# Attention steps reordered: turned columns in the bank of the small scores, queries and keys at the step's end, first maxima ahead of the last sums

## What was changed

On TensorE, the columns of group i+3 are turned into bank SW instead of XV, directly behind the two large scores; the product of queries and keys for group i+3 stands at the end of step i instead of at the start of step i+1; the small scores become a function of their own behind it. The values and the projection move ahead of the turned inverses. On ScalarE, the third copy of probabilities moves ahead of the copy of the inverses, and the columns are copied between two halves of the placement of values, ahead of the last exponentials. On GpSimd, the inverses of a group are spread at the start of the next step. On VectorE, normalising moves from the start of the next step to behind the second sums, and so do the first maxima.

```diff
 # TensorE
+            def scores_beyond(g, p):
+                if not exists(g):
+                    return
+                if exists(g + 1):
+                    pe.wait_ge(s_xt, g + 2)
+
                 wait(pe, s_sub, 3 * g)
...
             def columns(g, p):
-                wait(pe, s_ve, VE * (g - 1))
-                n.turn(pe, g, p, k.half(XV))
+                wait(pe, s_sub, 3 * (g - 1))
+                n.turn(pe, g, p, k.half(SW))
...
             def steps(i, p):
-                queries_keys(i + 2, p)
+                q = 1 - p
                 turn_probs(i, p, 0)
                 turn_probs(i, p, 1)
+                values(i + 1, q)
+                turn_probs(i, p, 2)
+                project(i - 1, q)
                 turn_inverses(i, p)
-                values(i + 1, 1 - p)
-                turn_probs(i, p, 2)
-                project(i - 1, 1 - p)
                 gather(i, p)
...
                 scores(i + 2, p)
+                columns(i + 3, q)
...
-                columns(i + 3, 1 - p)
+                queries_keys(i + 3, q)
+                scores_beyond(i + 2, p)
 # ScalarE
             def steps(i, p):
...
                 copy_probs(i, p, 1)
+                copy_probs(i, p, 2)
                 copy_inverses(i)
-                exps(i + 1, 1 - p, 0)
-                copy_probs(i, p, 2)
+                exps(i + 1, q, 0)
                 place_queries(i + 2, p)
-                exps(i + 1, 1 - p, 1)
+                exps(i + 1, q, 1)
...
-                place_values(i + 1, 1 - p)
-                exps(i + 1, 1 - p, 2)
+                place_values(i + 1, q)
+                columns(i + 3, q)
+                place_values_beyond(i + 1, q)
+                exps(i + 1, q, 2)
...
-                columns(i + 3, 1 - p)
 # GpSimd
             def steps(i, p):
+                spread_inverses(i, p)
                 mask_keys(i + 2, p)
                 n.low(pool, i + 3, 1 - p)
                 n.root(pool, i + 4, p)
-                spread_inverses(i + 1, 1 - p)
 # VectorE
             def steps(i, p):
...
-                normalise(i - 1, q)
                 n.scale(dve, i + 3, q)
-                maxima(i + 1, q, 0)
...
                 sums(i + 1, q, 1)
+                normalise(i, p)
+                maxima(i + 2, p, 0)
                 sums(i + 1, q, 2)
                 inverses(i + 1, q)
```

More of the change, by code:

```diff
@@ L590, in values @@
                 pe.wait_ge(s_xt, g + 1)
+                wait(pe, s_ve, VE * g)
                 for b in range(GB):
@@ L751, in columns @@
                 nc.scalar.activation(xt[:, p, :].rearrange("p (b t) -> p b t", b=GB),
-                                     k.turned(XV), ACT.Copy).then_inc(s_xt, 1)
+                                     k.turned(SW), ACT.Copy).then_inc(s_xt, 1)
             def place_keys(g, p):
@@ L785, in place_values, with place_values_beyond @@
                     nc.scalar.activation(dst[:, :, own], v[0:WIN, :, own], ACT.Copy).then_inc(s_ve, 1)
+            def place_values_beyond(g, p):
+                if not exists(g):
+                    return
                 v = bank[XV][:, 0:GB * D].rearrange("p (i r s f) -> p i r s f", r=2, s=2, f=16)
@@ L823, in steps @@
                 piece = quarter(i)
+                q = 1 - p
                 place_keys(i + 2, p)
                 copy_probs(i, p, 0)
-                n.high_by_scalar(act, i + 3, 1 - p)
+                n.high_by_scalar(act, i + 3, q)
                 copy_probs(i, p, 1)
+                copy_probs(i, p, 2)
                 copy_inverses(i)
-                exps(i + 1, 1 - p, 0)
-                copy_probs(i, p, 2)
+                exps(i + 1, q, 0)
                 place_queries(i + 2, p)
-                exps(i + 1, 1 - p, 1)
+                exps(i + 1, q, 1)
                 if piece:
                     em.bias(act, piece, bank[TA], columns_of_piece(piece))
-                place_values(i + 1, 1 - p)
-                exps(i + 1, 1 - p, 2)
+                place_values(i + 1, q)
+                columns(i + 3, q)
+                place_values_beyond(i + 1, q)
+                exps(i + 1, q, 2)
                 if piece:
                     em.copy(act, piece, bank[TA][:, 128:256], columns_of_piece(piece))
-                columns(i + 3, 1 - p)
                 if isinstance(i, int) and NG - 5 <= i < NG:
```

## The program it belongs to

```python
h = h + _L0_attn_ref(_layernorm(h, axis=-1), qkv_w, qkv_b, proj_w, proj_b)

xp = jnp.pad(x, ((0, 0), (0, pad), (0, 0)))
xw = xp.reshape(Bv, nW, W, Cv)
qkv = xw @ qkv_w + qkv_b
...
attn = jnp.einsum('bwihd,bwjhd->bwhij', q, k) * scale
attn = jax.nn.softmax(attn, axis=-1)
out = jnp.einsum('bwhij,bwjhd->bwihd', attn, v)
out = out.reshape(Bv, nW, W, Cv) @ proj_w + proj_b
```

## The kernel as it stood

| what | value |
|---|---|
| time, median of 3 runs (lowest to highest) | 1101.71 us (1099.12 to 1103.14) |
| the profiled execution's own time | 1099.62 us |
| its span in the profile | 1096.7 us |
| from 200 to 300 us of the span, inside attention: PE busy | 89.39 us |
| the same 100 us: DVE, ACT, POOL busy | 91.27, 85.72, 68.67 us |
| the same 100 us: granted TensorE clock | 1.00 of full speed |
| keys placed (L761) in two successive steps | at 203.23 and 211.82 us |

### Its profile

The page is one execution under the profiler, slowest core; times in us unless marked ns, Lnnn a source line. Parts: engine busy times, 40 slices in busy tenths (PEclk is TensorE's granted clock), DMA queues, the critical chain, the costliest instruction groups (busy, mean ns, idle before and its releaser), DMA issues. The chain is left out here.

```text
span 1096.7 us, 40020 instructions
## 1 busy us (share of the span) xinstructions
PE 967.6 (88%) x12420; PEld 769.7 (70%) x12420; DVE 937.2 (85%) x3456; ACT 759.3 (69%) x1971; POOL 493.0 (45%) x949
## 2 busy tenths in 40 slices
PE   3699888888959999999999999977777699999997
PEld 1366665566647999999999999866666456666664
DVE  1888999899967999999999999879999788888884
ACT  1688888888947777777777777644444377777774
POOL 1656676667613333332332332245555444444542
PEclk9899999999978999999999999989999799999999
DMA  5700000000000000000000000000000000000000
GB/s 204 252 7 7 1 1 0 0 0 0 2 1 2 3 0 0 0 0 0 0 0 0 0 0 1 3 1 0 0 0 0 1 9 16 14 14 16 16 15 19
DMA packets 6724, 16.63 MB, mean 15 GB/s; under 512 B 2631, under 2 KB 5607, under 8 KB 5863
## 3 DMA queue, kind: packets, MB, share of 16 engines
q1 hardware_dynamic: 6080, 15.67, 4.3%
q10 hardware_dynamic: 576, 0.13, 0.1%
HBM read 12.22 MB, written 3.05 MB: 14 GB/s over the span
## 5 line engine op out<-in xcount | busy, mean ns | idle before, releaser
L1312 ACT ACTIVATE e_hidden<-bank,consts 128x372 f32<-128x372 f32 x512 | 262.2, 567 | 65.8 <-PE bank L1223 61.2
L1250 PE MATMUL bank<-e_hidden,consts 128*64 128x186 f32 x2048 | 213.2, 321 | 0.0
L1223 PE MATMUL bank<-e_xt,w_hi 128*64 128x372 f16 x1024 | 174.0, 323 | 0.0
L1223 PE MATMUL bank<-e_xt,w_lo 128*64 128x372 f16 x1024 | 173.6, 323 | 0.0
L1250 PEld LDWEIGHTS bank<-e_hidden,consts 128*64 128x64 f32 x2048 | 152.8, 137 | 1.3
L258 POOL TENSOR_TENSOR var_eps<-variances,eps 93x4 f32<-93x4 f32 x128 | 28.2, 220 | 238.2 <-DVE variances L246 230.6
L262 POOL TENSOR_TENSOR rstd<-var_eps,neghalf 93x4 f32<-93x4 f32 x128 | 129.0, 1008 | 10.0
L313 POOL TENSOR_TENSOR norm_parts<-normed,norm_parts 93x256 f16<-93x256 f32 x128 | 85.9, 671 | 56.3 <-DVE norm_parts L295 54.4
L220 DVE BATCH_NORM_STATS2 stats<-residual 93x6 f32 (+1 forms) x512 | 86.4, 209 | 19.4 <-DMA residual<-tokens 19.1
L862 POOL TENSOR_TENSOR a_kmask<-a_k,consts 128x752 f32<-128x752 f32 x64 | 91.4, 1447 | 3.6 <-ACT a_k L761 3.1
L1356 DVE COPY e_weights<-bank 128x372 f32<-128x372 f32 x128 | 69.3, 542 | 19.3 <-PE bank L1237 15.3
(11 more groups left out here) (224 smaller groups left out, 2802.5 us busy)
## 6 DMA issues: line engine op xcount, KB each, us to landing
pixels<-in_x SPq DMA_DIRECT2D x4, 1536.0 KB, 8.5
out<-residual SPq DMA_DIRECT2D x32, 93.0 KB
residual<-in_txt SPq DMA_DIRECT2D x2, 1232.0 KB
consts<-in_f SPq DMA_DIRECT2D x1, 2418.5 KB, 23.9
consts<-in_f SPq DMA_DIRECT2D x1, 500.5 KB, 3.7
residual<-tokens SPq DMA_DIRECT2D x12, 32.0 KB, 2.1
consts<-in_f SPq DMA_DIRECT2D x1, 376.0 KB, 14.4
residual<-tokens ACTq DMA_DIRECT2D x4, 32.0 KB, 2.9
```

The lines of the kernel that those rows point to most:

```text
L1223: last = nc.tensor.matmul(bank[HB + c % AHEAD][s * D:(s + 1) * D, 0:N], w[:, c * 128 + s * D:c * 128 + (s + 1) * D], xt[:, p, 0:N], start= ...
L1250: last = nc.tensor.matmul(of_pair(YB + j % 2)[s * D:(s + 1) * D, e, :], w2[:, c, :], hid[:, c % RING, s * HALF:(s + 1) * HALF], start=c % ...
L1312: nc.scalar.activation(hid[:, c % RING, :], bank[HB + c % AHEAD][:, 0:N], ACT.Gelu, bias=b1[:, c:c + 1], scale=1.0 / WS0).then_inc(s_g, 1)
```

## Expected

ScalarE's own program was taken to bound the attention step of about 8.6 us. Waits of 1.6 + 1.3 - 0.88, less slack, left 1.75 us over 32 steps: 1102 + 56 = 1158 us; predicted 1157, range 1132 to 1174.

## Timing with the edit

Run time went up by 6.0%.

The changed kernel takes 1166.21 us as the median of 4 runs (1165.73 to 1167.95); the kernel before takes 1100.74 us beside it. The ratio is 1.0596, with a 95% interval of 1.0571 to 1.0620: the change makes the kernel slower by about 65 us.

A forecast was written before the change was run, and what follows sets the result against it.

The forecast's parts named there:

- The change removes the wait of 0.88 us between columns and keys: Attention, ScalarE: copying columns earlier has the product ready when keys are to be placed, worth 0.88 us a step.
- ScalarE will stand 1.6 us for the inverses: Attention: inverses turned behind the projection, which waits for the second probabilities' copy, make ScalarE wait about 1.6 us a step.
- ScalarE will stand 1.3 us for the columns: Attention: columns turned behind both large scores reach ScalarE late, so it waits about 1.3 us a step.
- The waits lie in one loop, so they add: Attention, loop through ScalarE and TensorE: two new waits less the removed one, 1.6 + 1.3 - 0.88 = 2.0 us a step.
- Slack elsewhere gives back 0.2 to 0.3 us a step: Attention: slack, such as the first copy no longer waiting for its turns, returns 0.2 to 0.3, leaving 1.75 us a step.
- The strongest rival: Attention, from the experiments: VectorE's last sums wait for later exponentials, so inverses come late; the projection is irrelevant. No chance given.

## Looking back

### Why the prediction held, and which of its terms did not

The main cause of the slower time is the order of TensorE's work: the turned inverses stand behind the projection, and the projection waits for ScalarE's second copy of probabilities, so that ScalarE, having sent that copy, stands 1.68 us a step until the turned inverses come back. This order alone, put into the kernel before, cost 50 us (1149.96 against 1099.94 us); undoing it alone in the changed kernel gave back 36 us (1130.23 against 1166.21 us).

- **"The change removes the wait of 0.88 us between columns and keys."** So it did: inside attention the trace after has no wait ahead of the keys.
- **"ScalarE will stand 1.6 us for the inverses."** Measured 1.68 us. The chain held link by link: the second copy ended at 183.05 in the trace after, the projection and the six turns followed, the inverses were there at 185.00, and one copy of 0.37 us was all that filled the time.
- **"ScalarE will stand 1.3 us for the columns", since they are turned behind the large scores.** Measured 1.17 us. With the last exponentials moved ahead of the columns to fill this time, the wait fell to 0.40 us and the kernel took 1139.54 us, 27 us less.
- **"The waits lie in one loop, so they add."** Shown: with the turns ahead of the projection again, or the last exponentials ahead of the columns, the changed kernel lost 36 and 27 us, with both moves 73 us, and it then took 1092.81 us. So nothing else in the change (the other bank, the product at the step's end, VectorE's new order) keeps the total above the time before. But the 0.88 us that the change removes brought no shorter step even then: it took 8.62 us, against 8.54 before, with VectorE busy for 8.38 of them.
- **"Slack elsewhere gives back 0.2 to 0.3 us a step."** This is the step that failed. The slack that it named, ScalarE's wait for the first turned probabilities, was only 0.04 us a step in the trace before (0.8 us in 19 steps), so nothing came back; a third wait came instead, of 0.37 us a step on the mean, of ScalarE for VectorE's normed part. VectorE's last sums wait 2.3 us for the last exponentials, which ScalarE now takes behind the columns and the placements, and the normed part stands behind those sums in VectorE's order; with the last exponentials ahead of the columns this wait was gone. The prediction followed the loop through ScalarE and TensorE only. So it had 1.75 us a step where the traces have 2.37, 56 us where the steps grew by 71 us (from the first keys placed to the last, 264.3 us before and 335.5 after); some of this was returned at the end of attention and beyond, and the whole is 65 us. That the forecast, 1157 us, is 9 us off and not more is in part owed to this return, which its sum did not have.

The strongest rival, that late inverses hold ScalarE up and not the projection, was wrong about what binds and right about what comes next: with the turns ahead of the projection TensorE still waited 0.61 us for GpSimd's spread inverses. With both moves TensorE has no such wait from 100 to 246 us, and ScalarE's for the turned inverses fell from 0.46 to 0.24 us a step; this fits the 10 us that both moves together gave beyond the sum of each alone.

Occupancy would have misled here. From 200 to 300 us of the kernel before, VectorE (91%) and TensorE (89%) were busier than ScalarE (86%), yet the loop ran through ScalarE. The Trainium skill, in "Perfetto Trace Analysis", section "Optimization Strategy", advises to find the gaps of an engine within a regime and the instruction that ends each; here the trace agrees: the gaps of 1.68 and 1.17 us, with TensorE's rows under them, are most of it, and with the third gap added and the old 0.88 us taken off they make 2.33 of the 2.37 us by which the step grew.

### What to carry to other kernels

When engines run a software pipeline in program order, draw the loop: for each engine, which work must come back from another engine, and what its own order puts between sending and receiving. A move that takes away one round trip of 0.88 us is worth nothing if it leaves another with 2 us of foreign work on the way and 0.4 us to fill it; so put work that waits (here a projection) behind work that others wait for, and put filler (here the last exponentials) in front of a receive. Follow the loop through every engine that the moved work feeds, since a wait that looked harmless on VectorE came back to ScalarE as a third one.

### What the runs showed of the hardware that was not expected

A tiny operation of VectorE, which adds two parts of the statistics in SBUF, 8 columns each (L234), took 1.12 us in one step of the kernel after, where its shortest execution before took 0.15 us. It ends with GpSimd's masking of the keys. VectorE's row and GpSimd's row, in the kernel after and then with both moves:

```profile
184.66 1.12 DVE L234 TENSOR_TENSOR means_squares<-stats 93x8 f32<-93x8 f32 x1
...
182.92 2.84 POOL L879 TENSOR_TENSOR a_kmask<-a_k,consts 128x752 f32<-128x752 f32 x2
```

```profile
188.51 1.27 DVE L234 TENSOR_TENSOR means_squares<-stats 93x8 f32<-93x8 f32 x1
...
186.91 2.85 POOL L879 TENSOR_TENSOR a_kmask<-a_k,consts 128x752 f32<-128x752 f32 x2
```

The masking is two instructions, put together in these rows, and VectorE's operation starts after the second (where the rows stand apart, at 239.07 us after a masking that began at 238.74). In the first case, 184.66 + 1.12 = 185.78 and 182.92 + 2.84 = 185.76; in the second, 188.51 + 1.27 = 189.78 and 186.91 + 2.85 = 189.76. The operation does not run slowly, it stands until GpSimd is done, and the profile counts that as busy. From 110 to 240 us its mean was 0.55 us before, 1.01 us after and 1.15 us with both moves, and its longest executions in that stretch were 0.69, 1.12 and 1.27 us. Before, the long ones, 11 of 15, ended with another and shorter instruction of GpSimd, a subtraction of 0.67 us; after, all end with the masking. So the new order adds 0.6 us a step to VectorE's busy time in the kernel with both moves. VectorE's maxima and subtractions with one input in PSUM took their usual 0.67 to 0.68 us during the masking. This agrees with the Trainium skill, "SBUF — State Buffer", section "Who interferes with whom": an operation of VectorE with two inputs in SBUF contends with a GpSimd instruction that reads SBUF, and the second to start is blocked until the first ends.

TensorE's clock also moved once inside attention: in the one step of the kernel after from 246.2 to 259.64 us the mean granted clock was 0.75 (0.50, the lower of its two levels of 1.2 and 2.4 GHz, from 250 to 255 us), and the step took 13.46 us where its neighbours took 10.8. In the profiled execution this is about 2.7 us of the 65. TensorE had been busy for about 70% of the time before, at a granted 1.00, and was again afterwards, at 1.00; what made the clock fall in this one step is not shown.
